# Loading the first head's operands ahead of the other three in the prologue of a decoder layer

**Profile.** One profiled execution on the slowest core, in us unless ns is written; L12 is line 12 of the kernel. 1 busy time (PEld: TensorE's weight loads), 2 busy tenths in 40 slices (PEclk: granted clock), 3 DMA queues, 4 the chain that ended last, 5 costly groups with the idle time before them and its releaser, 6 DMA issues.

```text
span 512.2 us, 9502 instructions
## 1 busy us (share of the span) xinstructions
PE 482.3 (94%) x3279; PEld 320.8 (63%) x3280; DVE 353.5 (69%) x850; ACT 332.2 (65%) x664; POOL 229.3 (45%) x423
## 2 busy tenths in 40 slices
PE   6859899999999999997998999999999999999997
PEld 5616333333333333333546999999999999899995
DVE  6849998888888788852447346776666776764354
ACT  4737776778787778787667583837556473838521
POOL 5407446777786878666683323221422423210000
PEclk9978999999999999999999999999999999999999
DMA  8775430015002400003369734334352534310000
GB/s 239 234 238 149 118 94 2 1 44 145 3 1 63 126 2 3 3 1 125 79 180 328 225 95 132 118 96 125 99 165 58 165 94 128 98 44 2 6 6 5
DMA packets 27631, 49.18 MB, mean 96 GB/s; under 512 B 3817, under 2 KB 15537, under 8 KB 27009
## 3 DMA queue, kind: packets, MB, share of 16 engines
q1 hardware_dynamic: 26736, 47.86, 32.3%
q0 software_dynamic: 320, 0.55, 0.4%
q10 hardware_dynamic: 528, 0.18, 0.1%
HBM read 43.67 MB, written 4.72 MB: 94 GB/s over the span
## 4 chain that ended last, share of the span: by engine, by line
PE 72%; DVE 14%; ACT 7%; DMA 3%; issue 3%; POOL 1%; SPq 0%; DVEq 0%; POOLq 0%; ACTq 0%
PE banks L1039 50%; PE banks L1151 12%; PE banks L1311 8%; DVE banks L864 7%; ACT probs L715 4%; DMA operands<-query_parts 1%; ACT logits L726 1%; DMA x_sb<-in_x 1%; DVE logits L942 1%; PE banks L1212 1%; DMA key_parts<-operands 1%; PE banks L1364 0%; DVE row_max L864 0%; ACT pT L736 0%; DVE probs L831 0%
## 5 line engine op out<-in xcount | busy, mean ns | idle before, releaser
L715 ACT ACTIVATE probs<-banks 128x512 f32<-128x512 f32 x288 | 155.6, 601 | 49.4 <-PE banks L1039 46.6
L864 DVE CUSTOM_DVE_ANT_0 banks<-banks,decay 128x1024 f32<-128x1024 f32 x128 | 154.1, 1249 | 28.3 <-PE banks L1039 28.1
L1039 PE MATMUL banks<-operands 115*128 115x512 bf16 (+4 forms) x736 | 144.0, 329 | 13.2 <-DVE row_max L864 6.7
L1039 PEld LDWEIGHTS banks<-operands 115*128 115x128 bf16 (+1 forms) x736 | 57.0, 98 | 121.4 <-ACT probs L715 59.0
L1039 PEld LDWEIGHTS banks<-mem,pT 128*128 128x128 f32 (+1 forms) x816 | 105.6, 191 | 7.8 <-ACT pT L736 0.2
L1039 PE MATMUL banks<-mem,pT 128*128 128x128 f32 (+1 forms) x816 | 109.5, 276 | 0.0
L736 ACT ACTIVATE pT<-banks 128x512 f32<-128x512 f32 (+1 forms) x104 | 60.4, 581 | 54.5 <-PE banks L1311 54.5
L942 DVE CUSTOM_DVE_ANT_0 logits<-banks,mring 128x512 f32<-128x512 f32 (+1 forms) x85 | 56.1, 668 | 38.5 <-PE banks L1039 28.7
L1151 PE MATMUL banks<-probs,v_ext 128*32 128x512 f32 x512 | 68.2, 604 | 1.3 <-ACT probs L715 0.5
L537 POOL TENSOR_TENSOR rstd<-mv,half_neg 128x1 f32<-128x1 f32 x16 | 8.8, 550 | 130.2 <-DVE mv L983 79.5
L550 POOL TENSOR_SCALAR mring<-mring 128x1024 f32<-128x1024 int32 (+1 forms) x46 | 43.8, 951 | 46.1 <-DMA mring<-in_mask_BxSxS_ik 44.2
(11 more groups left out here) (176 smaller groups left out, 508.7 us busy)
## 6 DMA issues: line engine op xcount, KB each, us to landing
mring<-in_mask_BxSxS_ik SPq DMA_DIRECT2D x39, 512.0 KB, 3.6
operands<-key_parts SPq DMA_DIRECT2D x8, 576.0 KB
operands<-query_parts SPq DMA_DIRECT2D x16, 288.0 KB
key_parts<-operands SPq DMA_DIRECT2D x10, 256.0 KB, 3.0
mem<-in_ctx SPq DMA_DIRECT2D x3, 832.0 KB, 9.2
mask<-in_mask_BxSxS_ik SPq DMA_DIRECT2D x9, 256.0 KB, 3.1
pT<-in_mask_BxSxS_ik SPq DMA_DIRECT2D x9, 256.0 KB, 3.2
query_parts<-operands SPq DMA_DIRECT2D x4, 384.0 KB, 4.2
```

The costliest lines, as they stand in the source:

```text
L715: act.activation(probs[:, to, :], PS[:, u % 3, :], ACT.Exp).then_inc(s_p, 1)
L864: dve.tensor_tensor_reduce(out=rows, in0=rows, in1=decay[:, off:off + S], scale=1.0, scalar=-3.0e38, op0=ALU.mult, op1=ALU.max, accum_out= ...
L1039: return pe.matmul(o, a, b, start=start, stop=stop, skip_group_check=alone)
```

**Old kernel.**

| what | value |
|---|---|
| time, median of 3 | 514.98 us (513.74 to 515.29) |
| the profiled execution | 514.29 us, its span 512.2 us |
| PE, DVE, ACT, POOL busy | 94%, 69%, 65%, 45% |
| chain that ended last, whole span | PE 72%, DVE 14%, ACT 7%, DMA 3%, issue 3% |
| chain by line, up to 90 us | DVE L864 33.0%, PE L1039 17.9%, DMA operands<-query_parts 7.1% |
| key_parts<-operands, 256 KB each | 3.0 us from issue to landing (median) |
| query_parts<-operands, 384 KB each | 4.2 us from issue to landing (median) |

**Task.**

```python
def attn(x, W_q, W_k, W_v, W_o, W_down_kv, W_up_k, W_up_v):   # H = 16 heads of 8
    q = x @ W_q; k = x @ W_k; v = x @ W_v
    latent_kv = (k + v) @ W_down_kv
    k_rec = heads(latent_kv @ W_up_k); v_rec = heads(latent_kv @ W_up_v)
    scores = einsum('bhqd,bhkd->bhqk', heads(q), k_rec) / sqrt(d)
    decay = exp(-0.01 * abs(t[:, None] - t[None, :]))
    attn = softmax(scores * decay, axis=-1)
    return merge(einsum('bhqk,bhkd->bhqd', attn, v_rec)) @ W_o

x = x + attn(layernorm(x), ...)
x = x + cross_attn(layernorm(x), ctx, mask, W, b)
x = x + ffn(layernorm(x), w_gate, w_up, w_down)
```

**Change tried.** The first group's lower operands are loaded by four DMAs in place of two: keys and first-half queries of head 0, counted on a semaphore of their own, then those of heads 1 to 3. TensorE waits for the first two ahead of unit 0 and for the other two ahead of unit 4. The upper remainders 4 to 7, which stood behind units 0 and 1 in pairs, stand behind units 1 and 2.

```diff
-            def load_keys(g, w, done):
+            def load_keys(g, w, done, h0=0, h1=HG):
...
-                src = k_scratch[w // 2, :, :, g * HG:(g + 1) * HG, :]
-                src = bass.AP(src.tensor, src.offset, [(HEADS * S, PARTS * HD), (HD * HEADS * S, PARTS), (1, HG * S)])
-                sp.dma_start(operand(g % NB, w)[0:PARTS * PARTS * HD, :, :].rearrange("p h n -> p (h n)"), src).then_inc(done, 16)
+                src = k_scratch[w // 2, :, :, g * HG + h0:g * HG + h1, :]
+                src = bass.AP(src.tensor, src.offset, [(HEADS * S, PARTS * HD), (HD * HEADS * S, PARTS), (1, (h1 - h0) * S)])
+                sp.dma_start(operand(g % NB, w)[0:PARTS * PARTS * HD, h0:h1, :].rearrange("p h n -> p (h n)"), src).then_inc(done, 16)
...
-            def load_queries(g, w, half, done):
+            def load_queries(g, w, half, done, h0=0, h1=HG):
...
-            load_keys(0, KL, s_op0)
+            load_keys(0, KL, s_oph, 0, 1)
             sp.wait_ge(s_scr0, 16)
-            load_queries(0, QL, 0, s_op0)
+            load_queries(0, QL, 0, s_oph, 0, 1)
+            load_keys(0, KL, s_op0, 1, HG)
+            load_queries(0, QL, 0, s_op0, 1, HG)
             sp.wait_ge(s_lo, 2 * NH)
             store_query(QL, 1, s_scr[QL])
...
                     if hg == 0:
-                        pe.wait_ge(s_op0, 16 * 2)
+                        pe.wait_ge(s_oph, 16 * 2)
...
+                if mu == TPB:
+                    pe.wait_ge(s_op0, 16 * 2)
...
-                if mu < 2:
-                    upper_remainder(4 + 2 * mu)
-                    upper_remainder(5 + 2 * mu)
+                if mu in (1, 2):
+                    upper_remainder(2 + 2 * mu)
+                    upper_remainder(3 + 2 * mu)
```

More of the change, by code:

```diff
@@ L242, in decoder_layer @@
         s_scaled = sem("scaled_ready"); s_hi = sem("hi_ready"); s_rem = sem("remainder_ready")
-        s_mid = sem("mid_ready"); s_lo = sem("lo_ready"); s_rps = sem("remainder_in_psum"); s_ulo = sem("upper_lo_ready"); s_scr = [sem(f"scratch_written_{w}") for w in range(4)]
+        s_mid = sem("mid_ready"); s_lo = sem("lo_ready"); s_rps = sem("remainder_in_psum"); s_ulo = sem("upper_lo_ready"); s_oph = sem("first_head_loaded"); s_scr = [sem(f"scratch_written_{w}") for w in range(4)]
         s_op = [[sem(f"lower_operands_loaded_{b}") for b in range(NB)], [sem(f"upper_operands_loaded_{b}") for b in range(NB)]]
@@ L351, in load_queries @@
                     sp.wait_ge(s_qz, 2)
-                src = q_scratch[w // 2, half, :, :, g * HG:(g + 1) * HG, :].rearrange("a d h n -> (a d) (h n)")
-                rows = queries(g % NB, w, half)[0:PARTS * PARTS * HD, :, :].rearrange("p h n -> p (h n)")
-                sp.dma_start(rows, src.unsqueeze(1).broadcast_to([PARTS * HD, PARTS, HG * BANK])).then_inc(done, 16)
+                src = q_scratch[w // 2, half, :, :, g * HG + h0:g * HG + h1, :].rearrange("a d h n -> (a d) (h n)")
+                rows = queries(g % NB, w, half)[0:PARTS * PARTS * HD, h0:h1, :].rearrange("p h n -> p (h n)")
+                sp.dma_start(rows, src.unsqueeze(1).broadcast_to([PARTS * HD, PARTS, (h1 - h0) * BANK])).then_inc(done, 16)
             def load_operand(g, w):
```

**Forecast.** A load sets the pace at first, then VectorE's chain to 62 us, so an earlier first unit should move everything behind it: 514.98 - 3.8 = 511.2 us, range 509.5 to 513.6.

**Effect.** Change in run time: +0.77%.

The kernel became slower: 518.38 us (517.11 to 518.82, 6 runs) against 514.36 us (512.96 to 515.29, 6 runs), a ratio of 1.0077 with a 95% interval of 1.0064 to 1.0090. The profiled execution took 518.27 us, with a span of 516.2 us where it was 512.2. PE, DVE, ACT and POOL were busy for 94%, 69%, 64% and 44% of it.

A forecast was written before the change was run, and what follows sets the result against it.

The forecast's parts named there:

- Loading head 0 by itself ends VectorE's first wait earlier: First group's operand load: 216 KB landing at about 26.8 us, VectorE starting at about 28.1, 3.4 us earlier.
- Heads 1 to 3 are there before the fifth unit: Remaining heads' loads: issued about 0.9 and 1.7 us late, but expected by 30 to 31 us, before unit 4 asks.
- Matmuls at half clock cost a few tenths among the first units: First units, remainders behind units 1 and 2: VectorE waits a few tenths, fifth unit at about 33.3 us, not 32.8.
- The clock stays at half through the context's transposes, the strongest way to slower: Ctx transposes: unit takes 1.7 us, not 1.2; over 5 us over ten units, ending about 517; slower given 0.06 overall.
- Slack of several microseconds in the upper stores and loads: Upper stores and loads, after the lower operand loads: said to have slack of several microseconds.
- GpSimd may take back a few tenths at the first shift loads: First shift loads: GpSimd, busy to 51.96 us with clears and weight loads, may take back a few tenths of a us.

**Why the prediction was wrong.**

The main cause of the measured outcome: the change brought the row maxima forward by almost 5 us but left GpSimd late, so that its three 4 KB loads of the upper shift rows (the split row maxima, which the first scores need) were issued behind the sync engine's operand loads for the next group (576 KB, then four of 288 KB) and not ahead of them. They landed 6.7 us after issue where it had been 1.6, and TensorE stood still for 6.32 us. With only GpSimd's order changed, so that these rows go out before its weight loads, the changed kernel takes 509.68 us against 513.60 for the old one (ratio 0.9920, 0.9899 to 0.9942).

- *Loading head 0 by itself ends VectorE's first wait earlier.* Right. I had the first unit on VectorE 3.4 us earlier, at 28.1; it started at 27.62 where it had been 31.47. The small load landed 3.3 us after its issue at 23.54, as the 3.0 us of the 256 KB stores had led me to expect.
- *Heads 1 to 3 are there before the fifth unit (one head and 128 queries each, four to a head) asks.* Right: VectorE went from the fourth unit to the fifth without a pause.
- *Matmuls at half clock cost a few tenths among the first units.* Did not happen. TensorE no longer idled 3.26 us before the first unit, the clock was 1.00 from 25 to 52 us where it had been 0.50 from 30.2 to 34.4, and the fifth unit started at 32.31, 1 us earlier than I had said. The chain of the old kernel had not been VectorE's alone there, as I read it: TensorE's matmuls at half clock were its pieces from 30.28 to 34.74 and from 38.48 to 41.25 us.
- *The clock stays at half through the context's transposes, the strongest way to slower.* Did not happen: the granted clock was 1.00 from 30 to 48 us, and the first half's row maxima were complete at 47.8 us where it had been 53.2.
- *Slack of several microseconds in the upper stores and loads.* The scores did not wait for them, but the step failed for what hangs on them: the second half of the lower queries is stored behind four loads, not two, so the upper keys were stored 1.0 us later and GpSimd's clears began at 42.23, not 41.21 (41.3 to 42.2 in the four profiled kernels with the split loads, 40.3 to 41.2 in the four without).
- *GpSimd may take back a few tenths at the first shift loads.* This is the step that failed. The cost was some 8 us and turned a gain into a loss. I looked at when GpSimd would be free, and a few tenths is what its lateness comes to if its rows land as fast as before; I put nothing for what would be in the DMA engines by then. Even the lateness alone, with those large loads held back, cost about 2 us. The sync engine starts the next group's loads 1.9 us after it begins its own shift rows, on the same signal that GpSimd waits for, and these loads had been behind GpSimd's rows only because GpSimd had been waiting for the data, not the data for GpSimd.

The sum, from the traces: the first score began at 61.09, not 58.35 (+2.74 us); at a clock of 0.60 in place of 1.00 the 19 matmuls from it on took 5.97 us, not 4.81 (+1.16). That is 3.9 us of the 4.0 us between the spans. What the fault cost in all is the distance to the changed kernel with GpSimd's rows first, 1.0077 - 0.9920 = 1.57% or 8.1 us of 514.36. With the large loads held until the rows had landed the ratio was 0.9966. So 1.11%, 5.7 us, came from the large loads ahead of the rows, and 0.46%, 2.4 us, from GpSimd's lateness with the clock that fell in it (2.0 us between the medians of the two kernels, measured side by side). The old kernel with three clears of 1.76 us added to GpSimd shows the same fault, rows landing in 7.2 us and 524.05 us in one run; holding the large loads or putting the rows ahead of the weight loads does nothing in the old kernel (ratios 0.9995 and 1.0004). With the split of the loads alone, and the rows first, the kernel took 509.72 us, so the move of the upper remainders is worth nothing that these runs can tell.

What stays open is how the delay of the rows divides between the two queues. In GpSimd's own queue the rows stood behind its weight loads, and the last of these, 48 KB issued at 52.43, landed 6.3 us later, at 58.7, shortly before the first row (issued at 52.96, landed 6.5 us later). With the large loads held back that weight load took 2.3 us and the rows 1.6. No run had the rows behind the large loads without weight loads ahead of them, so it is not shown that the large loads alone would have delayed them as much. The Trainium skill, "DMA: Bandwidth & Descriptors", section "Issuing engines are not separate DMA queues", says that loads issued by the sync engine and by GpSimd run on the same 16 DMA engines and interleave. The trace agrees: between 56.5 and 60 us, in the stall, the DMA engines worked on 94 packets of GpSimd's queue and on 167 of the sync engine's. The same page, section "Queues, rings and completion order", has each engine alternate between its queues packet by packet; these counts are not against it, and no run here tests it further.

**What to carry to other kernels.**

When a stage is brought forward, list every engine that has to issue something at its end and compare when each is free with the new time; the one that used to wait for the data is the one to check. Then look at the order in which small urgent transfers and large prefetches would be issued: an order that only timing keeps, and no wait enforces, can be lost as soon as one side moves. Put the small urgent transfer ahead of the issuing engine's own unhurried work, or let the prefetch wait for it.

**What the runs showed of the hardware.**

- Three loads of 4 KB from GpSimd's queue landed 1.5 to 1.7 us after issue with little traffic (DMA engines 18% busy from 54 to 58 us in the old kernel), and 6.5 to 7.1 us (6.9 to 8.3 in the old kernel with three more clears) when they stood behind GpSimd's weight loads and amid the sync engine's loads of 576 and 288 KB. With the same weight loads ahead and the sync engine's loads held back they took 1.6 to 1.9 us.
- The idle time of a stall is not its whole price: TensorE's clock was 0.50 in the 6.32 us of the changed kernel's stall, and 0.60 over the next 5.97. With the large loads held back, an idle time of 1.67 us was already followed by 0.55 over 6.53 us, for 19 matmuls that take 4.81 at the full clock.
- A small VectorE cast (16 x 128) took 1.05 us in the changed kernel where it takes 0.21:

```profile
45.72 3.55 POOL L498 MEMSET operands<- 64x2048 f32 x2
...
48.29 1.05 DVE L890 CAST shift_parts<-shift_r 16x128 bf16<-16x128 f32 x1
```

  It ended at 49.34, just after GpSimd's clears (45.72 + 3.55 = 49.27). In the run with GpSimd's rows first the clears ended at 48.63 and the cast, begun at 48.02, took 0.69; in the old kernel, with the clears long over, 0.21. The Trainium skill, "SBUF — State Buffer", section "SBUF: two separate sides", says that one pair of ports is shared by VectorE and GpSimd as an exclusive lock, held for a whole instruction, where the VectorE operation runs in a mode that uses both ports; these three durations agree with it, though the traces do not show the mode of the cast.
